# An attention and expert layer: the down products of the third shared chunk stand behind the last expert tile

## The chip, the cores and the metric

One Trainium2 chip, of which one core is used. The metric is the device time of one execution in microseconds (us), lower is better. TensorE (PE), VectorE (DVE), ScalarE (ACT), GpSimd (POOL) and SyncE (SP) run their own instruction streams in order and wait for each other by semaphores. TensorE's clock has two levels, 1.2 and 2.4 GHz; the profile gives what was granted as a share of the upper one.

## What is computed

One transformer layer on x of 2 x 1024 tokens with 128 channels: a modulated layer norm, low-rank causal attention with 16 heads, and a feed-forward part in which each token goes through a shared expert and through the two best of eight experts. The last part, cut to what the change touches:

```python
gates = softmax(relu(xf @ Wr1 + br1) @ Wr2 + br2)
tg, ti = top_k(gates, 2);  tg = softmax(tg / 2)
out = silu(xf @ Ws1 + bs1) @ Ws2 + bs2                  # the shared expert, hidden width 512
for e in range(8):
    h = silu(xf @ We1[e] + be1[e]) @ We2[e] + be2[e]    # the routed experts, hidden width 512
    out = out + sum(tg * (ti == e)) * h
x = x + gb * out
```

All of it is float32.

## The kernel before

The kernel is written engine by engine, every wait by hand. Attention comes first, then the router, and then the part that matters here.

**The tile loop.** The 2 x 2048 routed token rows are sorted by expert into 39 tiles (ROUTED) of 128 rows. For each tile i, POOL fetches the rows from memory by an indirect DMA (gather, L659), TensorE turns them (turn_rows, L1749), DVE copies the turned rows out (x_copy, L1307) and copies the tile's expert weights into place (up_copy L1318 and L1319, down_copy L1325), TensorE does the up product (up_tile, L1758, four float32 matmuls, which the trace shows as eight instructions), ScalarE the silu (L875), TensorE the down product (down_tile, L1769), ScalarE copies the result out (y_copy, L890), and POOL stores it by an indirect DMA (scatter, L666). TensorE's order in round i is: turn tile i + 2, up of tile i + 1, a piece of other work where the table PIECE_AT names one, down of tile i. POOL's order is: gather of tile i, scatter of tile i - 9; a scatter waits until ScalarE has copied the result of its tile.

**The shared expert.** Its 2048 tokens are cut into four chunks of 512. The up products of chunks 0 to 2 and the down products of chunks 0 and 1 are done before the loop. The rest stands in odd rounds of the loop: the four up products of chunk 3 (up_piece), four turns of the gates and two rounds of bias products (rounds 1 to 19), and then the four down pieces of chunk 2, in rounds 21, 23, 25 and 27. A down piece (down_piece) is the product of 128 tokens with the shared down weights, four float32 matmuls of 128x128 on L1594 and one bias product on L1601. The four pieces of chunk 3 stand behind the last tile. Both chunks write the same PSUM bank, bank[3] (the trace calls its tensor mx). DVE takes a finished chunk out of it in shared_out: L1264 multiplies the bank by the gate and thereby frees it (semaphore acc_done), L1267 adds x.

**The end.** When all scatters have landed, SP loads the two results of each token (L489, four DMAs), ScalarE scales the first of each by its weight (L906), DVE adds the second, multiplies by the gate and adds the shared part, in four rounds (L1360, L1363, L1364), and SP stores the output (L495) after each round. On DVE, whose queue is in order, shared_out(3) stands in front of the first round.

Nothing here is set by a scheduler: the order on each engine is the order of the code.

Of the kernel before, what the change touches and what calls it, by code (L numbers as in the profile page):

```python
# [144 lines left out]
def adaln_layer(nc, x, cT, wmod, wdqT, wdkvT, wuq, wuk, wuv, wo, wr1, br1, wr2, br2,  # L145
# [22 lines left out]
    ROUTED = (2 * TOK + NE * (P - 1)) // P  # L168
    ROWS = 8
    PIECES = [x for f in range(4) for x in (("up", 3, f), ("gates", f, 0))]  # L170
    PIECES += [("bias", 0, 0), ("bias", 1, 0)] + [("down", 2, f) for f in range(4)]
    PIECE_AT = {2 * m + 1: piece for m, piece in enumerate(PIECES)}
    assert len(PIECE_AT) == len(PIECES) and max(PIECE_AT) < ROUTED - 2
    FREE = 8
# [2 lines left out]
    with ExitStack() as ctx:  # L177
# [733 lines left out]
        def _(dve):  # L911
# [341 lines left out]
            def shared_out(c):  # L1253

                if c < FIRST_STEPS:
                    dve.wait_ge(s["dn_ready"], c + 1)
                    src = first_bank[c]
                else:
                    dve.wait_ge(s["shared_dn"], c - FIRST_STEPS + 1)
                    src = bank[3]  # L1260
                n = c if c < FIRST_STEPS else FIRST_STEPS + c
                gate = gB[:, 1, c // 2:c // 2 + 1, :].broadcast_to([P, 4, C])
                tiles = slice(4 * c, 4 * c + 4)
                dve.tensor_tensor(acc[:, tiles, :], src.rearrange("p (n c) -> p n c", n=4), gate,  # L1264
                                  ALU.mult).then_inc(s["acc_done"], 1)
                dve.wait_ge(s["acc_done"], n + 1)
                dve.tensor_tensor(acc[:, tiles, :], acc[:, tiles, :], x_sb[:, tiles, :], ALU.add)  # L1267

            def bias_out(c):

                tiles = slice(4 * c, 4 * c + 4)
                part = spare[:, c, :].rearrange("p (n c) -> p n c", n=4)
                dve.wait_ge(s["bias_ready"], c + 1)
                dve.tensor_tensor(part, bank[3].rearrange("p (n c) -> p n c", n=4),
                                  gB[:, 1, c // 2:c // 2 + 1, :].broadcast_to([P, 4, C]),
                                  ALU.mult).then_inc(s["acc_done"], 1)
                dve.wait_ge(s["acc_done"], FIRST_STEPS + c + 1)
                dve.tensor_tensor(acc[:, tiles, :], acc[:, tiles, :], part, ALU.add)
# [25 lines left out]
            def x_copy(i):  # L1304

                dve.wait_ge(s["xt_ready"], i + 1)
                dve.tensor_copy(xTg[:, i % 2, :], aux[:, i % 2, 0:P]).then_inc(s["xt_done"], 1)  # L1307

            def expert(i):
                return dve.value_load(tile_i[0:1, i:i + 1], min_val=0, max_val=NE - 1)  # L1310

            def up_copy(i, e):

                if i >= 2:
                    dve.wait_ge(s["up_ready"], NF * EARLY_UPS + i - 1)
                if i >= FREE:
                    dve.wait_ge(s["silu_done"], NF * EARLY_UPS + i - FREE + 1)
                dve.tensor_copy(wcur[:, i % 2:i % 2 + 1, 0:FF], weights[:, bass.ds(e, 1), 0:FF])  # L1318
                dve.tensor_copy(bcur[:, i % FREE, :], b1_sb[:, bass.ds(e * NF, NF)]).then_inc(s["up_w"], 1)  # L1319

            def down_copy(i, e):

                if i >= 2:
                    dve.wait_ge(s["dn_ready"], FIRST_STEPS + i - 1)
                dve.tensor_copy(wcur[:, i % 2:i % 2 + 1, FF:2 * FF],  # L1325
                                weights[:, bass.ds(e, 1), FF:2 * FF]).then_inc(s["down_w"], 1)
# [13 lines left out]
            for i in range(ROUTED):  # L1340
                if i + 2 < ROUTED:
                    x_copy(i + 2)
                    e2 = expert(i + 2)
                    up_copy(i + 2, e2)
                if i + 1 < ROUTED:
                    down_copy(i + 1, e)
                    e = e2
                kind, c, f = PIECE_AT.get(i - 1, ("", 0, 0))
                if kind == "bias":
                    bias_out(c)  # L1350
                elif (kind, f) == ("down", 3):
                    shared_out(c)
            shared_out(3)

            for g in range(4):
# [12 lines left out]
        def _(pe):  # L1368
# [221 lines left out]
            def down_main(c, i, dst):  # L1590

                for f in range(NF):
                    first = i == 0 and f == 0
                    ins = pe.matmul(dst[:, P * i:P * i + P], sT[c][f][:, P * i:P * i + P], sh_dn[:, f, :],  # L1594
                                    start=first, stop=True, skip_group_check=not first)
                return ins

            def down_bias(c, i, dst, first):

                n = 4 * c + i  # L1600
                return pe.matmul(dst[:, P * i:P * i + P], wT[:, P * n:P * n + P], be2_sb[:, :], start=first, stop=True,  # L1601
                                 skip_group_check=not first)
# [8 lines left out]
            def up_piece(c, f):  # L1611

                if f:
                    pe.wait_ge(s["shared_silu"], f)
                else:
                    pe.wait_ge(s["acc_done"], FIRST_STEPS)
                up_part(c, f, bank[2]).then_inc(s["shared_up"], 1)

            def down_piece(c, i):

                if i == 0:
                    if c >= EARLY_UPS:
                        pe.wait_ge(s["shared_silu"], NF)
                    pe.wait_ge(s["acc_done"], FIRST_STEPS + c)
                down_main(c, i, bank[3])
                ins = down_bias(c, i, bank[3], False)
                if i == 3:
                    ins.then_inc(s["shared_dn"], 1)
# [114 lines left out]
            def turn_rows(i):  # L1743

                pe.wait_ge(rows_in[i % FREE], 16 * (i // FREE + 1))
                if i >= 2:

                    pe.wait_ge(s["xt_done"], i - 1)
                pe.transpose(aux[:, i % 2, 0:P], xrow[:, i % FREE, :], ident[:, :]).then_inc(s["xt_ready"], 1)  # L1749
# [28 lines left out]
            for i in range(ROUTED):  # L1778
                if i + 2 < ROUTED:
                    turn_rows(i + 2)  # L1780
                if i + 1 < ROUTED:
                    up_tile(i + 1)
                kind, c, f = PIECE_AT.get(i, ("", 0, 0))
                if kind == "up":
                    up_piece(c, f)
                elif kind == "down":
                    down_piece(c, f)
                elif kind == "gates":
                    turn_gates(c)
                elif kind == "bias":  # L1790
                    first_bias(c)
                down_tile(i)
            for i in range(4):
                down_piece(3, i)


# [27 lines left out]
```

## Time and profile before

| | |
|---|---|
| three runs, median (lowest, highest) | 488.36 us (485.35, 495.79) |
| profiled execution: time, span | 489.37 us, 487.6 us |
| mean granted TensorE clock of the span | 0.951 |
| TensorE busy | 419.3 us (86%) |
| DVE busy | 319.3 us (65%) |
| ScalarE busy | 267.7 us (55%) |
| POOL busy | 140.6 us (29%) |

The span is the time from the first to the last instruction of the profiled execution; the rest of its time lies around it. A busy share is an average over stages with different limits, so it does not say what bounds one of them. PEld is TensorE's loading of weights, which lies beside its matmuls. Where the profile says "issue", the engine waited for nothing that the profile shows. Where it names a releaser of a wait, it is inferred from semaphores and may be one that had long been done.

### The profile page before, as it was taken

What the parts mean: (1) busy time and instruction counts of PE and PEld (TensorE: products, weight loads), DVE (VectorE), ACT (ScalarE), POOL (GpSimd) and SP (SyncE); (2) the same over time, 40 slices, a digit from 0 to 9 for tenths busy, and PEclk for the clock granted to TensorE, in tenths of its full rate; (3) what the DMA queues carried; (4) which work ended last, traced back from release to release, by engine and by line L of the source; (5) the groups of instructions that cost most, each with busy time, mean ns of one, the idle gap of its engine ahead of it and who ended that gap; (6) DMA issues with size and microseconds to landing.
All of it is one profiled execution on the core that took longest, in us unless ns stands there. A gap on an engine that the chain in (4) does not pass through costs nothing.

```text
span 487.6 us, 9016 instructions
## 1 busy us (share of the span) xinstructions
PE 419.3 (86%) x2945; PEld 246.1 (50%) x2964; DVE 319.3 (65%) x1140; ACT 267.7 (55%) x611; POOL 140.6 (29%) x234
## 2 busy tenths in 40 slices
PE   4679899989999999999999998888778779888970
PEld 3344433534435445345344343446667669777860
DVE  5666898898888888876878834347723344534527
ACT  3333657666676665755666776565244545443732
POOL 2160350100101201600701000220666665666420
PEclk9779999999999999989999999999988988999995
DMA  4333120141201203002000029000111111112043
GB/s 138 99 109 104 60 71 31 37 144 51 70 31 33 69 0 78 24 0 72 31 0 25 2 69 300 23 1 24 38 45 40 43 42 40 44 40 49 28 158 123
DMA packets 21307, 29.09 MB, mean 60 GB/s; under 512 B 3876, under 2 KB 15381, under 8 KB 20757
## 3 DMA queue, kind: packets, MB, share of 16 engines
q1 hardware_dynamic: 18333, 23.01, 15.8%
q0 software_dynamic: 2496, 5.12, 3.7%
q8 instruction: 24, 0.39, 0.3%
q10 hardware_dynamic: 432, 0.39, 0.3%
q14 instruction: 22, 0.18, 0.1%
HBM read 20.44 MB, written 7.80 MB: 58 GB/s over the span
## 4 chain that ended last, share of the span: by engine, by line
PE 67%; DVE 12%; issue 8%; ACT 5%; DMA 4%; another core or an unknown queue 2%; SPq 1%; POOL 0%; DVEq 0%; POOLq 0%; ACTq 0%
PE oacc L1513 14%; PE mx L1464 11%; PE sc L1493 11%; PE sc L1758 7%; PE oacc L1769 6%; DVE masked L1106 2%; PE sc L1633 2%; PE mx L1522 2%; PE sc L1498 2%; PE sc L1581 2%; ACT osb L771 2%; DVE mxp L1110 2%; DMA S<-q_parts 1%; ACT pr L875 1%
## 5 line engine op out<-in xcount | busy, mean ns | idle before, releaser
L763 ACT ACTIVATE pr<-sc 128x512 f32<-128x512 f32 (+1 forms) x304 | 157.2, 581 | 91.3 <-PE sc L1498 50.3
L1106 DVE CUSTOM_DVE_ANT_0 masked<-mx,later 128x128 f32<-128x128 f32 (+3 forms) x256 | 112.1, 486 | 19.3 <-PE mx L1464 18.4
L1464 PE MATMUL mx<-S 72*128 72x512 bf16 (+3 forms) x384 | 113.5, 334 | 10.3 <-DMA S<-q_parts 2.7
L1493 PE MATMUL sc<-S 75*128 75x512 bf16 (+3 forms) x384 | 111.2, 330 | 0.6 <-ACT pr L763 0.3
L1110 DVE TENSOR_REDUCE mxp<-mx 128x1 f32<-128x512 f32 x128 | 82.6, 685 | 23.5 <-PE mx L1464 22.9
L1513 PE MATMUL oacc<-pr,vb 128*32 128x512 f32 (+3 forms) x768 | 74.4, 501 | 0.4
L875 ACT ACTIVATE pr<-sc,bcur 128x128 f32<-128x128 f32 x156 | 44.5, 371 | 42.3 <-PE sc L1758 20.0
L1464 PEld LDWEIGHTS mx<-S 72*128 72x128 bf16 x384 | 35.0, 99 | 50.3 <-DVE mxp L1106 14.1
L1493 PEld LDWEIGHTS sc<-S 75*128 75x128 bf16 x384 | 35.7, 98 | 47.6 <-issue 23.3
L1758 PE MATMUL sc<-S,vb 128*128 128x128 f32 x312 | 45.7, 293 | 15.0 <-issue 14.7
L577 POOL CAST neg<-negm 128x16 bf16<-128x16 f32 x16 | 3.1, 196 | 166.8 <-DVE negm L1119 166.8
L1758 PEld LDWEIGHTS sc<-S,vb 128*128 128x128 f32 x312 | 41.0, 205 | 18.0 <-issue 17.5
L666 POOL DMA_INDIRECT token_results<-S,goal x39 | 39.1, 1001 | 35.5 <-ACT S L890 30.3
L1769 PE MATMUL oacc<-vb,pr 128*128 128x128 f32 x312 | 43.9, 286 | 5.7 <-ACT pr L875 3.6
L659 POOL DMA_INDIRECT pr<-hidden_rows,inv x39 | 39.0, 1000 | 26.0 <-DVE inv L1283 14.4
L1769 PEld LDWEIGHTS oacc<-vb,pr 128*128 128x128 f32 x312 | 39.9, 199 | 10.2 <-ACT pr L875 4.9
L1307 DVE COPY S<-mx 128x128 f32<-128x128 f32 x39 | 11.2, 286 | 51.3 <-PE mx L1749 31.0
L1498 PE MATMUL sc<-after,identb 128*128 128x128 bf16 (+1 forms) x161 | 37.5, 233 | 0.0
L1513 PEld LDWEIGHTS oacc<-pr,vb 128*32 128x32 f32 x768 | 19.7, 110 | 32.7 <-issue 16.5
L1318 DVE COPY vb<-S 128x512 f32 x39 | 16.9, 434 | 15.1 <-issue 15.0
L890 ACT ACTIVATE S<-oacc 128x128 f32<-128x128 f32 x39 | 11.3, 289 | 21.5 <-PE oacc L1769 17.2
L1106 DVE DVE_READ_ACCUMULATOR2_ANT mxp<- 128x1 f32 x256 | 21.1, 83 | 0.0
(245 smaller groups left out, 468.5 us busy)
## 6 DMA issues: line engine op xcount, KB each, us to landing
S<-q_parts SPq DMA_DIRECT2D x48, 96.0 KB
S<-k_parts SPq DMA_DIRECT2D x21, 192.0 KB
S<-in_we SPq DMA_DIRECT2D x1, 2048.0 KB, 9.8
S<-in_we SPq DMA_DIRECT2D x4, 512.0 KB, 10.3
parts<-token_results SPq DMA_DIRECT2D x4, 512.0 KB, 5.5
x_sb<-in_x SPq DMA_DIRECT2D x4, 256.0 KB, 4.0
hidden_rows<-parts SPq DMA_DIRECT2D x4, 256.0 KB, 2.4
out_y<-attn SPq DMA_DIRECT2D x4, 256.0 KB, 2.3
```

The costliest lines, as they stand in the source:

```text
L659: pool.indirect_dma_start(xrow[:, i % FREE, :], None, hd, bass.IndirectOffsetOnAxis(ap=inv[:, i:i + 1], axis=0)).then_inc(rows_in[i % FREE ...
L666: pool.indirect_dma_start(yd, bass.IndirectOffsetOnAxis(ap=goal[:, i:i + 1], axis=0), yst[:, i % ROWS, :], None).then_inc(y_stored[i % ROW ...
L763: act.activation(pr[:, group % NBUF, h:h + n, at:at + w], src, ACT.Exp, scale=float(DK) ** -0.5).then_inc(s["exp_done"], 1)
L875: ins = act.activation(hid[:, i % 2, P * f:P * f + P], sc[:, i % 2, P * f:P * f + P], ACT.Silu, bias=bcur[:, i % FREE, f:f + 1])
L1106: ins = dve.tensor_tensor_reduce(masked[:, d % 2, w * m:w * m + w], mx[:, a % RING, w * m:w * m + w], later[:, HALF - w:HALF], 1.0, LOWEST ...
L1110: ins = dve.tensor_reduce(mxp[:, c, place, h:h + n, i - 4 * c], mx[:, a % RING, 0:n * w].rearrange("p (h n) -> p h n", h=n), AX_X, ALU.max)
L1464: ins = pe.matmul(dst[:, w * m:w * m + w], S3[0:CROSS, r3, 1, q:q + P], S3[0:CROSS, r3, 0, kk:kk + w], start=(m == 0), stop=True, skip_gro ...
L1493: ins = pe.matmul(dst[:, w * m:w * m + w], S3[0:CROSS + 3, r3, 0, kk:kk + P], S3[0:CROSS + 3, r3, 1, q:q + w], start=(m == 0), stop=True, ...
L1498: ins = pe.matmul(dst[:, 0:n * w].rearrange("p (h n) -> p h n", h=n)[:, :, 0:P], identb[:, :], after[:, 0:n, :], start=False, stop=True, s ...
L1513: ins = pe.matmul(oacc[VW * h:VW * h + VW, c, at:HALF], vb[:, t % 2, j, h, :], pr[:, group % NBUF, h, at:HALF], start=(j == 0), stop=(j == ...
L1758: ins = pe.matmul(sc[:, i % 2, P * f:P * f + P], wcur[:, i % 2, P * f:P * f + P], xTg[:, i % 2, :], start=True, stop=True)
L1769: ins = pe.matmul(oacc[:, i % 2, 0:P], hid[:, i % 2, P * f:P * f + P], wcur[:, i % 2, FF + C * f:FF + C * f + C], start=(f == 0), stop=(f ...
```

## The change

The four down pieces of chunk 2 are taken out of the table of pieces and put behind the last tile, in front of those of chunk 3. On DVE, shared_out(2) moves from the loop to the place in front of shared_out(3). The pieces in rounds 1 to 19 stay where they are. Line numbers behind the edit on DVE are one lower in the changed kernel.

```diff
-    PIECES += [("bias", 0, 0), ("bias", 1, 0)] + [("down", 2, f) for f in range(4)]
+    PIECES += [("bias", 0, 0), ("bias", 1, 0)]
...
                 if kind == "bias":
                     bias_out(c)
-                elif (kind, f) == ("down", 3):
-                    shared_out(c)
+            shared_out(2)
             shared_out(3)
...
                 if kind == "up":
                     up_piece(c, f)
-                elif kind == "down":
-                    down_piece(c, f)
                 elif kind == "gates":
                     turn_gates(c)
                 elif kind == "bias":
                     first_bias(c)
                 down_tile(i)
-            for i in range(4):
-                down_piece(3, i)
+            for c in (2, 3):
+                for i in range(4):
+                    down_piece(c, i)
```

On TensorE, round 23 of the loop before, with the turn of tile 25, the up product of tile 24, the piece and the down product of tile 23 (sc and oacc are the PSUM tensors of the up and down products):

```order
L1749 MATMUL mx<-ident,pr 128x128 [waits xt_done,rows_in1]
L1758 MATMUL sc<-S,vb 128x128 [waits silu_done,up_w,xt_done]
L1758 MATMUL sc<-S,vb 128x128 x3
L1594 MATMUL mx<-sh_dn,masked 128x128 x2
L1594 MATMUL mx<-sh_dn,pr 128x128 x2
L1601 MATMUL mx<-be_sb,valt 128x128
L1769 MATMUL oacc<-vb,pr 128x128 [waits y_done,down_w,silu_done]
L1769 MATMUL oacc<-vb,pr 128x128 x3
```

The same round in the changed kernel:

```order
L1748 MATMUL mx<-ident,pr 128x128 [waits xt_done,rows_in1]
L1757 MATMUL sc<-S,vb 128x128 [waits silu_done,up_w,xt_done]
L1757 MATMUL sc<-S,vb 128x128 x3
L1768 MATMUL oacc<-vb,pr 128x128 [waits y_done,down_w,silu_done]
L1768 MATMUL oacc<-vb,pr 128x128 x3
```

The piece is gone, and the down product follows the up product of the next tile at once.

On TensorE behind the last tile (its down product is the first row), in the changed kernel; before, the rows from the second wait on (acc_done and shared_silu) stood directly behind the down product:

```order
L1768 MATMUL oacc<-vb,pr 128x128 x3
L1593 MATMUL mx<-sh_dn,masked 128x128 [waits acc_done]
L1593 MATMUL mx<-sh_dn,masked 128x128
L1593 MATMUL mx<-sh_dn,pr 128x128 x2
L1600 MATMUL mx<-be_sb,valt 128x128
...
L1593 MATMUL mx<-sh_dn,pr 128x128 [waits acc_done,shared_silu]
L1593 MATMUL mx<-sh_dn,pr 128x128 x3
L1600 MATMUL mx<-be_sb,valt 128x128
```

The wait for acc_done in front of chunk 3 is now one for DVE's L1264 of chunk 2, behind the last tile.

On DVE behind the last tile's copies (L1325), in the changed kernel; before, the pair L1264 and L1267 stood there once:

```order
L1325 COPY vb<-S 128x512
L1264 TENSOR_TENSOR S<-mx,gB 128x512
L1267 TENSOR_TENSOR S<-S,x_sb 128x512
L1264 TENSOR_TENSOR S<-mx,gB 128x512
L1267 TENSOR_TENSOR S<-S,x_sb 128x512
L1359 SCALAR_TENSOR_TENSOR parts<-parts,tw 128x128 x4
```

Both pairs now stand in front of the first round of the final sum (L1359, which was L1360).

## Rows read from the trace of the kernel before

**Rows 1.** The page: the chain by engine, and a group (busy, mean ns, idle before)
```profile
PE 67%; DVE 12%; issue 8%; ACT 5%; DMA 4%; another core or an unknown queue 2%; SPq 1%; POOL 0%; DVEq 0%; POOLq 0%; ACTq 0%
L666 POOL DMA_INDIRECT token_results<-S,goal x39 | 39.1, 1001 | 35.5 <-ACT S L890 30.3
```

**Rows 2.** Windows: busy us (instructions) by engine; granted clock, DMA share, GB/s
```profile
core 0: us, PE busy (x) PEld busy (x) DVE busy (x) ACT busy (x) POOL busy (x), PEclk, DMA share, GB/s
363.16:414.15 50.99, 42.32 (x303) 37.91 (x302) 18.96 (x65) 25.09 (x88) 32.20 (x33) 0.90 0.14 42
414.15:439.68 25.53, 21.89 (x176) 20.21 (x177) 11.58 (x39) 10.46 (x41) 15.91 (x17) 1.00 0.15 43
...
466.05:472.13 6.08, 6.08 (x43) 5.05 (x41) 0.00 (x0) 0.28 (x1) 1.44 (x2) 1.00 0.33 88
```

**Rows 3.** Timeline, ScalarE, silu of tiles 4, 20, 28: start, us, instruction, [idle before]
```profile
363.16 1.14 ACT L875 ACTIVATE pr<-sc,bcur 128x128 f32<-128x128 f32 x4 [0.73 <-issue]
...
414.15 1.14 ACT L875 ACTIVATE pr<-sc,bcur 128x128 f32<-128x128 f32 x4 [1.20 <-issue]
...
439.68 1.14 ACT L875 ACTIVATE pr<-sc,bcur 128x128 f32<-128x128 f32 x4 [1.31 <-issue]
```

**Rows 4.** Timeline, POOL, one pair of tiles
```profile
424.70 0.98 POOL L666 DMA_INDIRECT token_results<-S,goal  x1 [1.47 <-ACT S L890]
425.99 1.10 POOL L659 DMA_INDIRECT pr<-hidden_rows,inv  x1 [0.30 <-issue]
427.39 0.99 POOL L666 DMA_INDIRECT token_results<-S,goal  x1 [0.30 <-issue]
428.68 0.97 POOL L659 DMA_INDIRECT pr<-hidden_rows,inv  x1 [0.30 <-issue]
431.08 0.98 POOL L666 DMA_INDIRECT token_results<-S,goal  x1 [1.44 <-ACT S L890]
```

**Rows 5.** Timeline, the same pair: piece, down product of tile 23, its copy
```profile
426.72 0.61 PE L1594 MATMUL mx<-sh_dn,masked 128*128 128x128 f32 x4
...
428.12 1.16 PE L1769 MATMUL oacc<-vb,pr 128*128 128x128 f32 x8
...
430.53 0.28 ACT L890 ACTIVATE S<-oacc 128x128 f32<-128x128 f32 x1 [2.47 <-PE oacc L1769]
```

**Rows 6.** Timeline, POOL, two scatters that followed a stall, three tiles apart
```profile
380.13 0.98 POOL L666 DMA_INDIRECT token_results<-S,goal  x1 [1.54 <-ACT S L890]
...
389.42 0.98 POOL L666 DMA_INDIRECT token_results<-S,goal  x1 [1.74 <-ACT S L890]
```

**Rows 7.** Timeline behind the last tile: chunk 3's pieces, DVE, ScalarE's scaling, final sum
```profile
466.16 1.06 PE L1594 MATMUL mx<-sh_dn,pr 128*128 128x128 f32 x8
...
471.65 0.48 PE L1601 MATMUL mx<-be_sb,valt 9*128 9x128 f32 x2
472.17 0.69 DVE L1264 TENSOR_TENSOR S<-mx,gB 128x512 f32<-128x512 f32 x1 [8.29 <-PE mx L1601]
472.90 0.69 DVE L1267 TENSOR_TENSOR S<-S,x_sb 128x512 f32<-128x512 f32 x1
473.48 5.14 ACT L906 ACTIVATE parts<-parts,tw 128x128 f32<-128x128 f32 x16 [6.84 <-DMA parts<-token_results]
474.79 1.14 DVE L1360 SCALAR_TENSOR_TENSOR parts<-parts,tw 128x128 f32<-128x128 f32 x4 [1.20 <-ACT parts L906]
...
477.30 1.13 DVE L1360 SCALAR_TENSOR_TENSOR parts<-parts,tw 128x128 f32<-128x128 f32 x4
```

**Rows 8.** Timeline: a DVE copy and the up product that waits for it
```profile
425.35 0.31 DVE L1319 COPY bcur<-b_sb 128x4 f32 x1
...
425.75 1.13 PE L1758 MATMUL sc<-S,vb 128*128 128x128 f32 x8 [0.83 <-issue]
```

**Rows 9.** Timeline, TensorE: up products behind two longer pauses
```profile
358.60 2.05 PE L1758 MATMUL sc<-S,vb 128*128 128x128 f32 x8 [3.21 <-issue]
...
368.66 2.05 PE L1758 MATMUL sc<-S,vb 128*128 128x128 f32 x8 [2.20 <-issue]
```

## The prediction

> **What bounds the kernel now.** The chain of work that ended last gives TensorE 67% of the span [rows 1], so I first asked whether TensorE sets the pace where the four pieces stand now, and then what stands on the chain behind the last tile, where they go. The windows by stage come first [rows 2]: from 414.15 to 439.68, in which the pieces behind tiles 21, 23, 25 and 27 run, TensorE is busy 21.89 of 25.53 us. That looks like a bound. The second view speaks against it: the starts of ScalarE's silu, four instructions a tile [rows 3], counted from tile 0. Tile 4 starts at 363.16, tile 20 at 414.15, tile 28 at 439.68. Sixteen tiles take 50.99 us, 3.19 a tile, and the eight with our pieces take 25.53 us, again 3.19. Yet the earlier sixteen carry lighter pieces (one up matmul, four short turns, or four bias products), and part of them ran at half clock (granted 0.90 on average against 1.00 [rows 2]). Neither the weight of the piece nor the clock of TensorE shows in the pace.
>
> What does have this pace is POOL's queue [rows 4]. It issues scatter, gather, scatter, gather, and then stands still for 1.44 us until ScalarE has copied a result (L890): 424.70 to 431.08 is 6.38 us for two tiles, 3.19 each. Over the kernel this wait is 30.3 us [rows 1]. The copy itself is late: the down product of the tile with the piece ends at 428.12 + 1.16 = 429.28, and the copy starts only at 430.53, 1.25 us later, with ScalarE idle 2.47 us ahead of it [rows 5]. It starts 0.88 us after the gather that went out last has left POOL (428.68 + 0.97 = 429.65). The same picture stands in each of the four pairs. Why TensorE's result is seen so late the trace does not say; that it is seen when POOL has emptied its batch is all that I use. If so, a piece that ends 1.5 us earlier does not make the copy 1.5 us earlier.
>
> **What the change removes in the loop.** Four times eight matmul instructions on L1594 and two on L1601: 426.72 to the start of the down product at 428.12 is 1.40 us, and in the dense row at the end a piece takes 1.50 us (four from 466.16 to 471.65 + 0.48 = 472.13, 5.97 us) [rows 5, 7]. On DVE the two operations of shared_out(2) leave the loop too, 0.69 us each [rows 7]; DVE is busy 11.58 of the 25.53 us [rows 2], so they count as nothing. No DMA moves, and POOL's, SP's and ScalarE's orders stay as they are. So TensorE sheds 6.0 us. What the loop gives back of it is the unknown of this case. From below: nothing, as the equal paces say, and not a loss, since the clock's part is priced apart below. From above by POOL: without its stall a pair would take 424.70 to 429.65 plus one gap of 0.30, 5.25 us instead of 6.38, so 4 x 1.13 = 4.5 us at most. Between them I take the nearest row of a stretch with light pieces: there POOL sometimes gets three tiles out before it stalls, 380.13 to 389.42, 9.29 us, 3.10 a tile [rows 6]. Eight tiles at 3.10 instead of 3.19 give back **0.7 us**.
>
> A rule is to be weighed here. The row: POOL is busy 15.91 of the 25.53 us [rows 2], so its track has holes. By the Trainium skill (Perfetto Trace Analysis, What "DMA-bound" means) a kernel is bound by descriptor generation when the issuing engine's track is solid with slices. Read strictly, POOL would then not be the bound here, and TensorE's time would come back up to POOL's floor: that is the 4.5 us, and the sum below would be +1.2 us instead of +4.9. I hold to the row, as the holes all end on the late copy, which is itself tied to POOL's batch.
>
> **What it adds behind the last tile.** Now the second place. Before, the last four pieces (fourth chunk) run to 472.13, DVE takes the bank at 472.17 and ends its two operations at 472.90 + 0.69 = 473.59 [rows 7]. The next DVE operation, L1360 of the final sum, starts at 474.79: it waits for the loaded rows, which ScalarE scales from 473.48 on. So DVE has 1.20 us of slack there; that is all the cover that this place has.
>
> After the change the four pieces of the third chunk stand first, in the same place, and end at the same point of time after the last tile. The fourth chunk's first matmul waits until DVE has read the bank, which both chunks use: from 472.17 one operation, 0.69 us, to 472.86. TensorE sees a DVE result 0.09 us later (DVE's copy ends at 425.35 + 0.31 = 425.66, the matmul that waits starts at 425.75 [rows 8]): 472.95. Four more pieces, 6.0 us: 478.95. DVE starts 0.04 us later, as before, and its two operations take 473.59 - 472.17 = 1.42 us: 480.41. DVE's queue is in order, and shared_out(3) stands in front of the final sum, so L1360 starts at 480.44 instead of 474.79: **+5.65 us**. Put otherwise, 6.0 for the pieces, 0.85 for the exchange of the bank, less 1.20 of slack. The final rounds do not shrink: a round is 2.51 us (474.79 to 477.30), all DVE, and ScalarE's scaling, done at 473.48 + 5.14 = 478.62, is now ahead of all four. The four stores of the output follow the rounds and move with them.
>
> **The sum.** Against the profiled execution (489.37 us, span 487.6): + 5.65 - 0.7 = +4.95, so 494.3 us. The profiled execution lies 1.0 us above the median of the three runs (488.36), from which the same sum gives 493.3. I take the middle, **493.8 us**: 1.0% slower, which is within the 2% that a measurement of this kernel can tell from no change.
>
> **Rivals.**
> - *The loop gives back what POOL's floor allows.* Without pieces the copies come in time and POOL never stalls: 4.5 us back, net +1.15, from the middle of the two bases (488.86) 490.0 us. For it: TensorE's results come earlier by 1.5 us a pair, and at 86% busy it is the next candidate. Against it: the equal 3.19 with light pieces [rows 3].
> - *TensorE alone paces the loop.* All 6.0 us come back, net -0.35, 488.5 us. Against it: POOL's 5.25 us for a pair, which forbid it unless the order on POOL changes, and it doesn't.
> - *The clock falls (the side of slower).* Place: the second four pieces behind the exchange of the bank. The row: where TensorE had idled 3.21 us and 2.20 us, the next up products took 2.05 us [rows 9] against 1.13 at full clock [rows 8], so the granted clock had gone to 1.2 GHz. At the lower level 6.0 us of pieces become 12.0, net +4.95 + 6.0 = +10.95, 499.8 us, 2.2% slower. It decides if more than 80% of that chunk runs at the lower level (4.8 of the 6.0 us). Against it: the pause is only 0.85 us, after a stretch from 466.05 to 472.13 in which TensorE is busy throughout and the granted clock is 1.00 [rows 2]. The rule beside it: by the Trainium skill (TensorE: Matmul & The Clock Gate, HAM oscillation — how this bites in real kernels) a loop with pauses between short bursts of matmuls falls back to half clock and runs its next burst cold; that speaks against the change in the loop, where each pair now holds 1.5 us more of pause. The price there is bounded by the rows again: the sixteen tiles of which part ran at the lower clock kept 3.19 a tile, so in the loop I count nothing for it.
>
> **How the numbers follow.** Forecast (loop gives back 0 to 2 us, own range 492.5 to 494.5 plus about 1.5 either way for the scatter of the runs): 0.66. POOL's floor: 0.20. All of TensorE's time: 0.04. The clock in the last chunk: 0.08. Anything else: 0.02. The range leaves out the clock case and reaches to the floor case with a little of the runs' scatter (485.35 to 495.79 before): 489.0 to 498.0. Over 2% faster would need 9.8 us, more than the pieces cost at all: 0.02. Over 2% slower is the clock case with a part of the rest: 0.09. Within 2%: 0.89.
>
> **What would show each step.** In the profile after: the silu starts of tiles 20 and 28 still about 25 us apart (23 or less means the floor rival); POOL's stalls before the scatter still there; behind the last tile two runs of about 6 us on the products' line with a pause of under 1 us between, DVE's last L1267 ending some 14.3 us after the first matmul of the pieces (480.41 - 466.16) instead of 7.4 (473.59 - 466.16), and the first round of the final sum right behind it without a wait; ScalarE's scaling far ahead of it. The prediction is wrong if the tiles without pieces run clearly under 3.0 us, if the granted clock in the last chunk is below 1, or if the final sum starts on ScalarE's scaling and not on shared_out(3).

## The result, and the profile after

The changed kernel took 492.74 us in the median of 26 runs (486.83 to 508.98), the kernel before 485.81 us in as many runs beside it. The ratio is 1.0122 [1.0093, 1.0151], which is +5.9 us [4.5, 7.3] on 485.81: about one per cent slower, where 1.0% was forecast. Two repetitions gave 1.0118 [1.0053, 1.0184] and 1.0103 [1.0064, 1.0141].

Some executions of either kernel are slower by more than 1.5%, at a lower granted clock: the ratio leaves them out and so is smaller than that of the two medians, and the rows below come from the second repetition (span 490.7 us), since the trace of the first result is of such an execution (span 503.8 us).

The page of the changed kernel, the chain by engine and the scatter's group, answer to [rows 1]:

```profile
PE 65%; DVE 12%; issue 9%; ACT 7%; another core or an unknown queue 3%; DMA 2%; SPq 1%; DVEq 0%; POOL 0%; ACTq 0%; POOLq 0%
L666 POOL DMA_INDIRECT token_results<-S,goal x39 | 39.4, 1010 | 37.5 <-ACT S L890 31.4
```

Windows of the changed kernel from the silu of tile 20 to that of tile 28, columns as in [rows 2]; and under them the silu of these two tiles in the timeline of ScalarE, for [rows 3]:

```profile
core 0: us, PE busy (x) PEld busy (x) DVE busy (x) ACT busy (x) POOL busy (x), PEclk, DMA share, GB/s
409.42:435.43 26.01, 19.93 (x146) 18.99 (x147) 11.49 (x39) 10.57 (x41) 16.05 (x17) 0.87 0.15 42
```

```profile
409.42 1.14 ACT L875 ACTIVATE pr<-sc,bcur 128x128 f32<-128x128 f32 x4 [1.19 <-issue]
...
435.43 0.88 ACT L875 ACTIVATE pr<-sc,bcur 128x128 f32<-128x128 f32 x3 [1.30 <-issue]
```

In this trace the loop lost its pieces and kept its pace: 26.01 us for eight tiles, 3.25 a tile, against 3.19 with them (another trace without the pieces follows under the loop-only kernel). TensorE executes 146 instructions there instead of 176, but at a mean granted clock of 0.87 instead of 1.00. POOL waits for ScalarE's copies as long as before, 31.4 us against 30.3 [rows 1].

Timeline of the changed kernel on POOL, one stall and what follows, for [rows 4]:

```profile
420.24 0.97 POOL L659 DMA_INDIRECT pr<-hidden_rows,inv  x1 [0.30 <-issue]
423.85 1.05 POOL L666 DMA_INDIRECT token_results<-S,goal  x1 [2.65 <-ACT S L890]
425.21 0.97 POOL L659 DMA_INDIRECT pr<-hidden_rows,inv  x1 [0.30 <-issue]
426.48 1.07 POOL L666 DMA_INDIRECT token_results<-S,goal  x1 [0.31 <-issue]
```

The stall is longer (2.65 us instead of 1.44) and comes less often. Behind the last tile, timeline of TensorE, DVE and ScalarE, for [rows 7]:

```profile
463.62 0.61 PE L1593 MATMUL mx<-sh_dn,masked 128*128 128x128 f32 x4
...
469.12 0.48 PE L1600 MATMUL mx<-be_sb,valt 9*128 9x128 f32 x2
470.47 1.13 PE L1593 MATMUL mx<-sh_dn,pr 128*128 128x128 f32 x8 [0.88 <-DVE S L1264]
...
476.04 0.48 PE L1600 MATMUL mx<-be_sb,valt 9*128 9x128 f32 x2
...
469.63 0.69 DVE L1264 TENSOR_TENSOR S<-mx,gB 128x512 f32<-128x512 f32 x1 [8.66 <-PE mx L1600]
...
477.28 0.69 DVE L1267 TENSOR_TENSOR S<-S,x_sb 128x512 f32<-128x512 f32 x1
477.89 1.13 DVE L1359 SCALAR_TENSOR_TENSOR parts<-parts,tw 128x128 f32<-128x128 f32 x4
...
475.06 1.28 ACT L906 ACTIVATE parts<-parts,tw 128x128 f32<-128x128 f32 x4 [0.16 <-DMA parts<-token_results]
```

Two runs of pieces with a pause of 0.88 us between them. From the first piece to the end of the last L1267 it is 477.28 + 0.69 - 463.62 = 14.35 us, against 7.43 before. The first round of the final sum follows at once, 14.27 us behind the first piece instead of 8.63, which is +5.64 us; ScalarE's scaling no longer holds it.

### The profile page after: what moved, and what is told of

Same layout as the page of the kernel before. It is cut to its first block, busy times and chain, and to the rows that moved or that the text cites. A ratio compares the mean times of both kernels' runs of the same rounds, so it can differ in the third digit from the quotient of the medians.

```text
span 503.8 us, 9016 instructions
## 1 busy us (share of the span) xinstructions
PE 436.5 (87%) x2945; PEld 255.8 (51%) x2964; DVE 320.0 (64%) x1140; ACT 268.8 (53%) x611; POOL 140.6 (28%) x234
## 4 chain that ended last, share of the span: by engine, by line
PE 68%; DVE 11%; issue 9%; ACT 6%; DMA 2%; another core or an unknown queue 2%; SPq 1%; DVEq 0%; POOL 0%; ACTq 0%; POOLq 0%
PE oacc L1512 14%; PE mx L1463 11%; PE sc L1492 11%; PE sc L1757 6%; PE oacc L1768 6%; PE mx L1593 2%; PE mx L1521 2%; ACT pr L875 2%; DVE masked L1106 2%; PE sc L1497 2%; PE sc L1580 2%; ACT osb L771 2%; DVE mxp L1110 1%; PE mx L1600 1%
## 5 line engine op out<-in xcount | busy, mean ns | idle before, releaser
L1463 PE MATMUL mx<-S 72*128 72x512 bf16 (+3 forms) x384 | 116.2, 341 | 9.3 <-DVE mxp L1106 2.0
L1492 PE MATMUL sc<-S 75*128 75x512 bf16 (+3 forms) x384 | 114.1, 338 | 0.6 <-ACT pr L763 0.3
L1512 PE MATMUL oacc<-pr,vb 128*32 128x512 f32 (+3 forms) x768 | 78.2, 522 | 0.4
L1768 PE MATMUL oacc<-vb,pr 128*128 128x128 f32 x312 | 46.2, 295 | 12.3 <-ACT pr L875 8.3
L1757 PE MATMUL sc<-S,vb 128*128 128x128 f32 x312 | 46.9, 298 | 10.3 <-issue 9.9
L1768 PEld LDWEIGHTS oacc<-vb,pr 128*128 128x128 f32 x312 | 42.2, 209 | 17.3 <-ACT pr L875 9.0
L1757 PEld LDWEIGHTS sc<-S,vb 128*128 128x128 f32 x312 | 42.3, 210 | 12.8 <-issue 12.0
L1497 PEld LDWEIGHTS sc<-after,identb 128*128 128x128 bf16 x176 | 17.4, 99 | 7.4
```

The costliest lines, as they stand in the source:

```text
L1463: ins = pe.matmul(dst[:, w * m:w * m + w], S3[0:CROSS, r3, 1, q:q + P], S3[0:CROSS, r3, 0, kk:kk + w], start=(m == 0), stop=True, skip_gro ...
L1492: ins = pe.matmul(dst[:, w * m:w * m + w], S3[0:CROSS + 3, r3, 0, kk:kk + P], S3[0:CROSS + 3, r3, 1, q:q + w], start=(m == 0), stop=True, ...
L1497: ins = pe.matmul(dst[:, 0:n * w].rearrange("p (h n) -> p h n", h=n)[:, :, 0:P], identb[:, :], after[:, 0:n, :], start=False, stop=True, s ...
L1512: ins = pe.matmul(oacc[VW * h:VW * h + VW, c, at:HALF], vb[:, t % 2, j, h, :], pr[:, group % NBUF, h, at:HALF], start=(j == 0), stop=(j == ...
L1757: ins = pe.matmul(sc[:, i % 2, P * f:P * f + P], wcur[:, i % 2, P * f:P * f + P], xTg[:, i % 2, :], start=True, stop=True)
L1768: ins = pe.matmul(oacc[:, i % 2, 0:P], hid[:, i % 2, P * f:P * f + P], wcur[:, i % 2, FF + C * f:FF + C * f + C], start=(f == 0), stop=(f ...
```

## Experiments

**The two halves of the change, each alone.** First the changed kernel again, as the measure for the rest.

> The changed kernel as it is, for a trace of an undisturbed execution. Theory A (the prediction's steps): silu starts of tiles 20 and 28 about 25 us apart; behind the last tile two runs of about 6.0 us of pieces with a pause of 0.85 us, so about 14.3 us from the first piece to the end of the last L1267; ratio about 1.010. Theory B (two errors that cancel): the loop gives back 3.5 to 4.5 us, so tiles 20 to 28 take 21 to 22 us, and the second run of pieces falls to the lower clock and takes 9 to 10 us, so 17.5 to 18.5 us from the first piece to the end of the last L1267; the ratio is the same.

> The changed kernel once more, beside the next three on one chip. In the trace of a_after the second run of pieces ran at the lower clock from 467.1 on (10.7 us instead of 6.0). If the clock falls there in about half of the executions, the times stand in two heaps about 4.5 us apart, the lower one near ratio 1.008 to 1.010, the upper one near 1.018 to 1.020; if it nearly always falls, one heap near 1.019; if hardly ever, one near 1.010.

Measured 490.95 and 492.04 us, the ratios given above. In the first one's trace the tiles 20 to 28 take 25.46 us, as by theory A, and the second run of pieces 10.68 us at the lower clock, as in theory B; the twelve times of the second stand in no two clear heaps.

*Loop only:* the third chunk's pieces stand nowhere; DVE copies x in its place, and the fourth chunk's wait for the bank is taken back by one.

```diff
...
-            shared_out(2)
+            dve.tensor_copy(acc[:, 8:12, :], x_sb[:, 8:12, :])
             shared_out(3)
...
-                    pe.wait_ge(s["acc_done"], FIRST_STEPS + c)
+                    pe.wait_ge(s["acc_done"], FIRST_STEPS + 2)
...
-            for c in (2, 3):
-                for i in range(4):
-                    down_piece(c, i)
+            for i in range(4):
+                down_piece(3, i)
```

> The loop's part alone: the four pieces of chunk 2 stand nowhere, and DVE copies x into their place of the sum instead (the product of chunk 2 with the shared down weights is left out). Behind the last tile only chunk 3's pieces stand, as before. Theory A: the loop is paced by POOL's batches, it gives back 0 to 2 us, forecast 0.7, ratio 0.9985. Theory B: 3.5 to 4.5 us, ratio 0.991 to 0.993. If TensorE alone paced the loop: 6 us, ratio 0.988.

Measured 484.53 us, ratio 1.0002 [0.9975, 1.0029]: taking four pieces, 6.0 us at full clock, out of the loop gives back -0.1 us [-1.4, 1.2].

Windows of this kernel, tiles 20 to 28 and from the first gather to the last scatter, and the second of these in the kernel before:

```profile
410.06:433.18 23.12, 18.45 (x152) 17.10 (x150) 10.91 (x35) 10.85 (x42) 14.94 (x16) 1.00 0.15 44
338.90:462.45 123.55, 99.58 (x739) 91.56 (x738) 53.65 (x178) 58.68 (x206) 78.40 (x78) 0.92 0.15 42
```

```profile
342.73:467.88 125.15, 103.31 (x779) 94.10 (x778) 53.72 (x179) 57.70 (x206) 78.04 (x78) 0.95 0.15 42
```

Here the eight tiles do run faster, 2.89 us each at a granted clock of 1.00, below the 3.0 that the prediction named as a sign against it. Yet the gain does not reach the end: from the silu of tile 20 to the end of the last scatter it is 462.45 - 410.06 = 52.4 us, 53.7 in the kernel before, and 52.3 in the tail-only kernel below (from 409.28), which has the pieces. Over the loop the granted clock fell from 0.95 to 0.92, so that TensorE's busy time fell by 3.7 us and not by 6.0. What the time would have been at an equal clock was not tried.

*Tail only:* the pieces stand in the loop as before and once more behind the last tile.

```diff
-    PIECES += [("bias", 0, 0), ("bias", 1, 0)]
+    PIECES += [("bias", 0, 0), ("bias", 1, 0)] + [("down", 2, f) for f in range(4)]
...
-            def down_piece(c, i):
+            def down_piece(c, i, last=True):
...
-                if i == 3:
+                if i == 3 and last:
                     ins.then_inc(s["shared_dn"], 1)
...
+                elif kind == "down":
+                    down_piece(c, f, last=False)
```

> The tail's part alone: the four pieces of chunk 2 stay in the loop and are done once more behind the last tile, in front of chunk 3's. DVE takes chunk 2 behind the last tile only. Theory A: +5.65 us, ratio 1.0115. Theory B: +9 to +10 us, ratio 1.019 to 1.021.

Measured 489.48 us, ratio 1.0113 [1.0062, 1.0165], +5.5 us [3.0, 8.0]. The two halves add up to the whole: the cost is the tail, and the loop pays nothing back that can be told from the noise.

**Twice the work in the loop.** The kernel before, with the products of each of the four pieces done twice; this adds 6.0 us to TensorE in the rounds 21 to 27.

```diff
+                if c == 2:
+                    down_main(c, i, bank[3])
+                    pe.matmul(bank[3][:, P * i:P * i + P], wT[:, P * (4 * c + i):P * (4 * c + i) + P], be2_sb[:, :],
+                              start=False, stop=True, skip_group_check=True)
                 down_main(c, i, bank[3])
```

> The kernel before with each of the four pieces in rounds 21, 23, 25, 27 done twice (the products of three of the four are so added twice). TensorE has 6.0 us more in the loop. Theory A (POOL's batches set the pace, a piece lies beside them): 0 to +1.5 us, ratio 1.000 to 1.003. Theory B (the loop feels most of a piece's time): +3.5 to +6 us, ratio 1.007 to 1.012.

Measured 486.32 us, ratio 1.0044 [1.0014, 1.0074], +2.1 us [0.7, 3.6]. Taking 6.0 us out changes nothing, and adding 6.0 us costs a third of it. That is what a stage does whose pace is set elsewhere at 3.19 us a tile: by an estimate from [rows 2], with 21.89 + 6.0 us TensorE would need 27.89 / 8 = 3.49 a tile, 8 x 0.30 = 2.4 us more than that pace. The window of this kernel from tile 20 to 28, and its timeline (TensorE, ScalarE, POOL):

```profile
419.37:445.42 26.05, 26.05 (x210) 24.36 (x210) 10.75 (x35) 11.07 (x42) 14.91 (x17) 1.00 0.13 39
```

```profile
428.78 1.16 PE L1773 MATMUL oacc<-vb,pr 128*128 128x128 f32 x8
...
429.97 0.28 ACT L890 ACTIVATE S<-oacc 128x128 f32<-128x128 f32 x1 [2.26 <-PE oacc L1773]
...
436.77 0.28 ACT L890 ACTIVATE S<-oacc 128x128 f32<-128x128 f32 x1 [2.32 <-PE oacc L1773]
...
427.66 0.97 POOL L659 DMA_INDIRECT pr<-hidden_rows,inv  x1 [0.30 <-issue]
```

TensorE has no gap left, and two tiles with one doubled piece take 436.77 - 429.97 = 6.80 us, 3.40 a tile. Here the copy starts 0.03 us after its product's end (429.94); the last of POOL's DMAs ahead of it had left at 427.66 + 0.97 = 428.63, 1.31 us earlier, where in the kernel before it left 0.37 us behind the product's end [rows 4, 5].

**The tail, step by step.** *Another bank:* the fourth chunk's pieces write bank[2], so that they need not wait for L1264.

```diff
-                    src = bank[3]
+                    src = bank[3 if c == 2 else 2]
...
-                    pe.wait_ge(s["acc_done"], FIRST_STEPS + c)
-                down_main(c, i, bank[3])
-                ins = down_bias(c, i, bank[3], False)
+                    else:
+                        pe.wait_ge(s["acc_done"], FIRST_STEPS + c)
+                down_main(c, i, bank[3 if c == 2 else 2])
+                ins = down_bias(c, i, bank[3 if c == 2 else 2], False)
```

> The changed kernel with chunk 3's pieces in another PSUM bank (that of the up pieces, free by then), so that they do not wait for DVE. Theory A (two runs of pieces and the exchange of the bank stand on the path): 0.85 us less than the changed kernel, the pieces one run of 12.0 us, ratio to before about 1.009. If the pause of 0.88 us is what lets the clock fall, the clock stays at 1.00 through all eight pieces and the upper heap of times is gone (1.8 to 3 us less than the changed kernel on average). Rival: the clock falls by what the loop left behind, then it falls here as well, in the second half of the pieces.

Measured 490.66 us, ratio 1.0119 [1.0075, 1.0163]. Times cannot separate it from the changed kernel. The timeline can:

```profile
461.41 0.61 PE L1593 MATMUL mx<-sh_dn,masked 128*128 128x128 f32 x4
...
467.31 1.16 PE L1593 MATMUL sc<-sh_dn,pr 128*128 128x128 f32 x8
...
474.15 0.69 DVE L1267 TENSOR_TENSOR S<-S,x_sb 128x512 f32<-128x512 f32 x1
```

The row at 467.31 shows no wait, and the stretch is 474.84 - 461.41 = 13.43 us in place of 14.35. By the timeline the exchange of the bank is 0.9 us of the cost.

*Another order on DVE:* shared_out(3) stands between the third and the fourth round of the final sum.

```diff
             shared_out(2)
-            shared_out(3)
...
             for g in range(4):
+                if g == 3:
+                    shared_out(3)
```

> The changed kernel with shared_out(3) on DVE moved from in front of the final sum to between its rounds 2 and 3. Theory A (DVE's order turns the second run of pieces into time): three rounds run while the pieces run; only shared_out(3)'s 1.42 us stand on DVE's path, +1.4 - 0.1 against before, ratio 1.002 to 1.003, whatever the clock does (a second run of 10.7 us ends before the third round does, or within 1 us of it). Rival (the end waits for the pieces in another way, or something else of the move costs): ratio still 1.008 or more.

Measured 486.21 us, ratio 1.0019 [0.9987, 1.0052]: +0.9 us [-0.6, 2.5], nearly all of the cost is gone. DVE's timeline of this kernel:

```profile
468.71 1.14 DVE L1360 SCALAR_TENSOR_TENSOR parts<-parts,tw 128x128 f32<-128x128 f32 x4 [1.33 <-ACT parts L906]
...
476.21 0.68 DVE L1264 TENSOR_TENSOR S<-mx,gB 128x512 f32<-128x512 f32 x1
476.93 0.69 DVE L1267 TENSOR_TENSOR S<-S,x_sb 128x512 f32<-128x512 f32 x1
477.54 1.13 DVE L1360 SCALAR_TENSOR_TENSOR parts<-parts,tw 128x128 f32<-128x128 f32 x4
```

The first round starts as soon as ScalarE has scaled, while TensorE is still busy with the fourth chunk (to 472.84). Only the two operations of shared_out(3), 1.4 us, are left on the path. So the 6.0 us of pieces became time not because TensorE was busy, but because DVE's queue made work that was ready wait behind them.

*The pause filled:* four matmuls into a bank that nobody reads stand in the pause.

```diff
+                if c == 3:
+                    pe.wait_ge(s["shared_silu"], NF)
+                    for f in range(NF):
+                        pe.matmul(bank[2][:, 0:P], sT[3][f][:, 0:P], sh_dn[:, f, :], start=True, stop=True)
```

> The changed kernel with four matmuls of the pieces' kind (0.9 us, into a free bank) in the pause between the two runs of pieces. If the pause lets the clock fall: clock 1.00 through all pieces, the second run 6.0 us, one heap of times at ratio 1.010 to 1.012. Rival (the pause has no part in it): the clock falls in the second run as often as in the changed kernel, two heaps, up to ratio 1.02.

Measured 493.16 us, ratio 1.0154 [1.0108, 1.0200]: no gain. It was meant for the clock, which the windows of the two runs of pieces show in the first and in the second repetition of the changed kernel:

```profile
459.97:465.94 5.97, 5.97 (x42) 4.94 (x40) 0.00 (x0) 0.28 (x1) 1.34 (x2) 1.00 0.32 89
466.82:477.50 10.68, 10.68 (x40) 8.82 (x40) 0.58 (x1) 5.14 (x16) 0.00 (x0) 0.51 0.33 128
```

```profile
463.62:469.59 5.97, 5.97 (x42) 4.94 (x40) 0.00 (x0) 0.28 (x1) 1.33 (x2) 1.00 0.31 83
470.47:476.52 6.05, 6.05 (x40) 5.01 (x40) 0.58 (x1) 5.09 (x16) 0.00 (x0) 1.00 0.61 236
```

The same pause of 0.88 us, the same work ahead of it, and once the second run of pieces is done at a granted clock of 0.51, once at 1.00. In the tail-only and the other-order kernel, and in the changed kernel with a short memset below, all with the same pause, it was 1.00 as well; in the trace of the first result it fell. What decides it is open, and since the clock stayed at 1.00 in four of six traces with the pause, the one trace of the filled version (1.00 too) settles nothing.

**What sets the pace of the loop.** The first attempt loads POOL's own queue: behind each gather of rounds 14 to 37 stands a memset with a wait for its end.

```diff
                 if i < ROUTED:
                     gather(i)
+                if 14 <= i < 38:
+                    chained(pool.memset(later[:, :], 0.0))
```

> The kernel before with one more POOL operation, a memset of 128x512 (0.52 us where the kernel has one in its first stage), behind each of the 24 gathers of tiles 14 to 37; nothing else changes. POOL's queue so becomes some 12.5 us longer (13 to 15 with its semaphore), while its stalls in that stretch are about 0.6 us a tile, 15 us for 24 tiles. Theory A (the loop's pace is POOL's batch plus a stall that comes behind it whatever its length): the added time is felt in full, +10 to +15 us, ratio 1.02 to 1.03, and the stalls before the scatters are as long as before. Rival (the loop's pace is set elsewhere, by TensorE and the copies, and POOL only waits for it): the memsets fall into the stalls, 0 to +4 us, ratio 1.000 to 1.008, and the stalls shrink.

Measured 484.07 us, ratio 0.9971 [0.9939, 1.0003]. 14.3 us of added POOL work cost nothing, so POOL's own instructions do not set the pace of the kernel before as my step had it. But the timeline of this kernel (POOL, then TensorE's product of tile 21 and its copy) shows more:

```profile
401.89 1.21 POOL L659 DMA_INDIRECT pr<-hidden_rows,inv  x1 [0.30 <-issue]
403.09 0.54 POOL L675 MEMSET later<- 128x512 f32 x1
403.91 1.09 POOL L666 DMA_INDIRECT token_results<-S,goal  x1 [0.28 <-POOL later L675]
405.31 0.97 POOL L659 DMA_INDIRECT pr<-hidden_rows,inv  x1 [0.30 <-issue]
...
404.69 1.16 PE L1771 MATMUL oacc<-vb,pr 128*128 128x128 f32 x8
...
405.89 0.28 ACT L892 ACTIVATE S<-oacc 128x128 f32<-128x128 f32 x1 [1.25 <-PE oacc L1771]
```

The copy starts 0.04 us after the product's end (405.85), where it was 1.25 us before [rows 5], and the stall is gone. The windows of the same kernel, tiles 20 to 28:

```profile
398.32:419.93 21.61, 21.29 (x176) 20.16 (x177) 13.17 (x36) 11.03 (x40) 17.95 (x20) 1.00 0.14 41
```

Eight tiles in 21.61 us, with the pieces, and TensorE busy throughout. The tiles were faster, and yet the loop did not end earlier, as the scatters came behind: with the memset POOL's own round is 3.4 us from gather to gather above, so here POOL itself is full, and this kernel says nothing for or against a cost of the DMAs. That called for a shorter memset, which would leave POOL room for 2.65 us a round.

```diff
+        tick = sb("tick", [P, 8], F32)
...
+                chained(pool.memset(tick[:, :], 0.0))
```

> The kernel before, with one short POOL memset (128x8 of a scratch tensor) and its wait behind the gather of each round, to the end of POOL's queue. In the run with the longer memsets the copies started 0.2 us after their products instead of 1 to 6 us, the stalls of POOL were gone and the silu of tiles 20 to 28 came every 2.70 us instead of 3.19; but POOL's own round had grown to 3.2 us, so that its scatters came behind at the end and the time fell by only 0.3%. Theory (the batch): it is POOL's indirect DMAs issued directly behind each other that make TensorE's results seen late; any instruction with a wait between them ends that. Then the short one does it as well, POOL's round is 0.97 + 0.1 + 0.28 + 1.0 + 0.30 = 2.65 us, TensorE's is 21.89 / 8 = 2.74 us, and the loop runs at 2.75 a tile: 24 tiles from 4 to 28 save 24 x 0.44 = 10.6 us, about 475 us against 485.5, ratio 0.978 (0.97 to 0.985). Rival (the length): the pause of 0.8 us that the long memset made between two DMAs is what helped; then the short one changes little, copies are late as before, tiles 3.1 to 3.2 us apart, ratio 0.995 to 1.003.

Measured 485.11 us, ratio 0.9919 [0.9844, 0.9994] from four runs: between the two forecasts (0.978 and 0.995 to 1.003), and clear of the first. The timeline of POOL, and the product of tile 23 with its copy:

```profile
422.28 0.97 POOL L660 DMA_INDIRECT pr<-hidden_rows,inv  x1 [0.30 <-issue]
423.25 0.12 POOL L675 MEMSET tick<- 128x8 f32 x1
425.05 1.09 POOL L667 DMA_INDIRECT token_results<-S,goal  x1 [1.69 <-ACT S L892]
...
420.03 1.16 PE L1771 MATMUL oacc<-vb,pr 128*128 128x128 f32 x8
...
424.00 0.28 ACT L892 ACTIVATE S<-oacc 128x128 f32<-128x128 f32 x1 [2.52 <-PE oacc L1771]
```

The copy is late again (2.81 us), and the stalls are back: POOL sends more tiles before each, and the mean stays (3.24 us a tile from 20 to 28). So an instruction between the DMAs is not enough. That the time between them is what helped is not shown: with the long memset, as with the doubled pieces, TensorE was also busy throughout.

The same memset in the changed kernel:

> The changed kernel with the same short POOL memset in each round. Theory (the batch), if the short memset works: without the pieces TensorE needs (21.89 - 6.0) / 8 = 1.99 us a tile in tiles 20 to 28, POOL 2.65, so POOL's queue alone sets 2.65 to 2.7 a tile there; against the kernel before with the memset (2.75) the loop gives back 0.4 to 0.9 us of the 6.0, the tail costs 5.65 as measured, and the time is 4.7 to 5.3 us above that kernel: ratio to the kernel before 0.988 (0.980 to 0.996). Rival 1 (TensorE sets the pace once the results are seen in time): the tiles go down to 2.0 to 2.3 us, 3.5 to 6 us come back, and the time is within 2 us of the kernel before with the memset: ratio 0.976 to 0.984. Rival 2 (the length): as the changed kernel, ratio 1.008 to 1.014.

Measured 490.35 us, ratio 1.0104 [1.0040, 1.0167]: as the changed kernel, which is the second rival.

Now every kernel so far can be put to one measure, from the first gather's start to the last scatter's end. In the kernel before, with the pieces left out, and in the tail-only kernel:

```profile
342.73 1.20 POOL L659 DMA_INDIRECT pr<-hidden_rows,inv  x1 [14.42 <-DVE inv L1283]
...
466.91 0.97 POOL L666 DMA_INDIRECT token_results<-S,goal  x1 [0.39 <-ACT S L890]
```

```profile
338.90 1.20 POOL L659 DMA_INDIRECT pr<-hidden_rows,inv  x1 [15.04 <-DVE inv L1283]
...
461.48 0.97 POOL L666 DMA_INDIRECT token_results<-S,goal  x1 [0.39 <-ACT S L890]
```

```profile
339.30 1.20 POOL L659 DMA_INDIRECT pr<-hidden_rows,inv  x1 [15.07 <-DVE inv L1283]
...
460.60 0.97 POOL L666 DMA_INDIRECT token_results<-S,goal  x1 [0.39 <-ACT S L890]
```

125.2, 123.6 and 122.3 us for 78 indirect DMAs, 1.60, 1.58 and 1.57 us for each, though a row has 1.0 us and a gap of 0.3 us. The last run takes 14 of the 78 off POOL; SP fetches other rows by plain DMAs.

```diff
...
+            for i in [i for i in range(ROUTED) if i % FREE in (2, 5, 7)]:
...
+                sp.dma_start(xrow[:, i % FREE, :], hd[P * (i % NT):P * (i % NT) + P, :]).then_inc(rows_in[i % FREE], 16)
...
-                if i < ROUTED:
+                if i < ROUTED and i % FREE not in (2, 5, 7):
                     gather(i)
```

> The kernel before, in which 14 of the 39 gathers (tiles 2, 5 and 7 of each eight) are left off POOL's queue: SP fetches 128 rows that lie in a row in memory by a plain DMA in their place, so these tiles work on other tokens' rows than the reference's. Everything else, TensorE's pieces included, is as before. What the traces so far show: from the start of the first gather to the end of the last scatter it takes 122.3 to 129.1 us for 78 indirect DMAs in every kernel (before 125.2; pieces left out 123.6; pieces doubled 129.1; long memsets on POOL 123.8; short memsets 123.3), 1.57 to 1.65 us for one, though POOL's own row for one is 1.0 us and 0.3 us of gap. Theory (the indirect DMA): each keeps something behind POOL busy for about 1.6 us, and that sets the loop's pace. Then 64 of them need 102 us, and TensorE is the next bound: 28 tiles at 2.74 us, 11 at 1.96, with 6 to 9 us until the first result is out and 3 behind the last, 107 to 111 us in place of 125; so 14 to 18 us less, 467 to 471 us against 485, ratio 0.966 (0.958 to 0.978), and the silu of tiles 20 to 28 2.75 to 2.9 us apart. Rival (the chain of a tile): the pace of 3.2 us is that of a tile's turns of copies, products and waits between TensorE, DVE and ScalarE, and POOL only follows; then fewer DMAs on POOL's queue change nothing, tiles stay 3.1 to 3.2 us apart and the ratio is 0.995 to 1.003.

Measured 469.5 us, ratio 0.9615 [0.9543, 0.9686]. Timeline of POOL, first and last, and windows from the silu of tile 4 to that of 20, and on to 28:

```profile
340.23 1.20 POOL L666 DMA_INDIRECT pr<-hidden_rows,inv  x1 [14.97 <-DVE inv L1290]
...
449.00 0.96 POOL L673 DMA_INDIRECT token_results<-S,goal  x1 [0.39 <-ACT S L897]
```

```profile
358.41:400.77 42.36, 36.43 (x283) 32.21 (x283) 18.14 (x62) 24.85 (x88) 25.40 (x25) 1.00 0.15 47
400.77:424.35 23.58, 22.46 (x185) 21.15 (x185) 12.13 (x39) 10.77 (x40) 13.86 (x15) 1.00 0.17 49
```

109.7 us instead of 125.2, within the 107 to 111 expected; the tiles come every 2.65 us, and every 2.95 where the heavy pieces are (expected 2.75 to 2.9), with TensorE busy 22.46 of 23.58 us. Here, as with the doubled pieces, the weight of the pieces shows in the pace. From tile 4 to 20, where TensorE is not full (36.43 of 42.36 us), POOL has 25 rows, 1.7 us for each, against 33 in 50.99 us before [rows 2], 1.5 for each: the time follows the number of indirect DMAs more closely than that of the tiles (2.65 against 3.19 us). That 14 fewer of them make it faster is shown. That each DMA by itself keeps something busy for 1.6 us is not: the change also takes gathers out from between the scatters of POOL's queue, and TensorE is close to its own bound. What takes the 1.6 us, and why TensorE's results are seen late in some tiles, no row shows, and it stays open.

No kernel that computes everything was clearly faster than the kernel before: the short memset in it comes nearest (0.9919 [0.9844, 0.9994]), from too few runs to rest on.

## Why the prediction came out near, and which steps failed

- **The sum.** Forecast +4.95 us on the profiled execution; measured +5.9 [4.5, 7.3]. With nothing in place of the 0.7 us that the loop was to give back, the sum would have been +5.65, nearer to it.
- **The tail (+5.65 us).** Held in each part where the clock stays at 1.00: the stretch was forecast at 14.3 us and is 14.35; 0.85 for the exchange of the bank is 0.9 by the version with two banks; the final sum starts without a wait, 5.64 us later. The tail alone costs 5.5 us.
- **"Eight tiles at 3.10 instead of 3.19 give back 0.7 us."** This step failed in size: the loop-only kernel gave back -0.1 us [-1.4, 1.2], which does not exclude 0.7 but gives no sign of it. The lower bound, nothing, was the one to take. The row for it was weaker than it read, though: in [rows 2] TensorE is busy 42.32 us in sixteen tiles, 2.65 a tile, and 21.89 in eight, 2.74 a tile, since the lighter pieces met a lower clock. Two stretches in which TensorE is about equally busy cannot show that its work does not matter; the loop-only and the doubled kernel had to. The eight tiles did run below 3.0 us in the loop-only trace (2.89), the sign that was named against the prediction, but the end of the loop did not move.
- **"What does have this pace is POOL's queue."** The place was right, its cost was not. I read POOL's floor from its instruction rows, 5.25 us for a pair of tiles, and held that 4.5 us could come back; the added memsets show that POOL's own instructions have room, and over the whole loop there are 1.6 us for each indirect DMA, 6.4 for a pair. The loop-only kernel (at most 1.2 us back) excludes the 4.5 us of the POOL-floor rival, which was given 0.20.
- **The rule against the change.** The Trainium skill (Perfetto Trace Analysis, What "DMA-bound" means) calls a kernel bound by descriptor generation when the issuing engine's track is solid with slices. POOL's track has holes here, and still 14 indirect DMAs fewer took 18.7 us [15.2, 22.2] off. In this kernel the measurement decides against the strict reading by which TensorE's time would come back.
- **All of TensorE's time comes back.** Excluded by the loop-only kernel, even for the 3.7 us by which TensorE's busy time fell there. TensorE becomes the bound only when it is given more work (doubled pieces, +2.1 us) or when fewer indirect DMAs run.
- **The clock in the last pieces.** Given 0.08, which may have been too little: it happened in two of six traces with that pause, the first result's among them, and in the first repetition the second run of pieces took 10.68 us instead of 6.05, so +4.6 us against the 6.0 priced. "After a stretch in which TensorE is busy throughout" was the argument against it, and it does not protect.
- **The clock in the loop.** Counted as nothing. In the second repetition the granted clock of tiles 20 to 28 was 0.87 where it had been 1.00, on which the trace agrees with the rule that spoke against the change (the Trainium skill, TensorE: Matmul & The Clock Gate, HAM oscillation — how this bites in real kernels). In the first repetition it was 0.89, at 3.18 us a tile; in the loop-only kernel it was 1.00 there, at 2.89 a tile, and 0.92 over the whole loop against 0.95 before. So the faster tiles went with the higher clock, and that a lower clock costs nothing in the loop is not shown. Shown is the sum of both: with the pieces gone and the clock as it then was, the loop ended no earlier.

## What to carry to other kernels

To price a piece of work that moves, compare the time of its whole stage under different loads of the same engine, as the loop-only and the doubled kernel did here; eight tiles of one trace were too short for it (23.1 to 26.0 us with the same work). A stage paced by something else can hide the piece fully, and the place it goes to may not. Do not take an instruction row as the cost of a DMA: divide the time from first to last by their number, and see whether it changes when they get fewer. And where late work feeds an engine with an in-order queue, put it behind what is ready: moving two operations on DVE took back nearly all that the four moved pieces had cost.

## What the runs showed of the hardware that was not expected

- Over the loop there are about 1.6 us for each indirect DMA of 128 rows (1.57 to 1.60 in the three kernels above), while its row on POOL has 1.0 us. With 64 instead of 78 of them it is 109.7 us, 1.71 for each, with TensorE near its bound.
- ScalarE's copy starts 1.25 us after the recorded end of TensorE's product in the row of the kernel before and 2.81 with the short memset, but 0.04 with the long memset and 0.03 with the doubled pieces, in the rows shown. What makes the delay is not shown: in the two kernels without it TensorE was busy throughout, so the memset need not be what ended it.
- The granted clock of a run of pieces behind a pause of 0.88 us was 0.51 in one execution and 1.00 in another of the same code, with equal rows ahead of it.
